# Attention scores from three bf16 parts: one 96-row contraction in place of three fp32r rows of parts

## The chip, the cores and the metric

The kernel runs on one NeuronCore of a Trainium2 chip. Its engines are named as in the profile: PE (TensorE, matrix products), PEld (its weight loads), DVE (VectorE), ACT (ScalarE), POOL (GpSimd) and SP (SyncE, which only issues transfers here). The metric is the device time of one execution in microseconds.

## The reference

One transformer layer on x of 4 batches x 256 tokens x 512 features: `x + attention(layernorm(x)) + experts(layernorm(x))`. The attention has 32 heads of 16 features and 8 key/value groups:

```
scores = einsum('bhqd,bhkd->bhqk', q, k)          # causal, then softmax(scores / 4)
ctx    = einsum('bhqk,bhkd->bhqd', weights, v)
out    = ctx @ Wo + bo
```

The groups are laid out so that batch b takes its keys from groups 2b and 2b+1 of all four batches: step g of a batch works on group 2b + g//4 and the keys of batch g%4, for four heads. The experts are 16 of width 256, the best 4 by a sigmoid gate for each token, and a shared one beside them.

## The kernel before

The work of the experts is cut into 47 slots of 128 gathered rows. Attention is cut into 4 sequences (one a batch) of 8 steps g. `BESIDE` says which slots lie beside which step; steps 0, 3, 5 and 7 have two slots, the others one. All engines' orders are written out by hand and joined by semaphores.

The order on PE within step g: `scores(b, g)` (three products of 512 columns, keys by queries, with a row for minus the maximum, so that the exponent needs no bias); for g < 4 `project` (queries of the next batch); then for each slot `rows_transpose`, `z_transpose` of the slot before, `gate_up` (12 products), in the first slot `scores_for_max` of the step four further on, `down` of the slot before (6 products), and `weighted` of the step before. After step 7 comes `output_projection`.

`scores_for_max` makes the scores a first time, queries by keys, only to find each row's maximum: for two query tiles `qt` x 4 heads one product of 256 key columns, and a product of the identity with a mask for every two heads. It fills PSUM banks 0 to 3. DVE takes the maxima from there (`maxima`, line 799), PE transposes them into bank 3 (`maxima_transpose`), ACT copies them out and sends them with a DMA into one row of `q_pack` (`minus_maxima`).

To keep fp32 accuracy, queries and keys are split into a high part (ACT, `high_part`, line 451) and a low part (DVE, `low_part`, line 655), both fp32r, in `stage`. They go to DRAM (`q_parts`, `k_parts`) and come back laid out by head. `pack_half(eng, half, b)` issues six DMAs for half of the heads: three times 16 rows of keys of 4 KB each and three times 16 rows of queries for 16 heads, each row in pieces of 1 KB. Half 0 lies in partitions 0 to 47, half 1 in 64 to 111, with the maximum's row behind. For the next batch half 0 is packed from ACT's queue at g = 4, half 1 after the copies of `context_evac`. For the first batch SP packs both. PE waits for `packed[half]` before the `scores_for_max` of step 4 (half 0 of the next batch) and of step 0 (half 1 of this one).

Of the kernel before, what the change touches and what calls it, by code (L numbers as in the profile page):

```python
# [23 lines left out]
F32 = mybir.dt.float32  # L24
# [8 lines left out]
P = 128  # L33
# [22 lines left out]
VG = G * HD + NE  # L56
QROWS = 3 * HD
VCOL = 3 * HD + 1
# [20 lines left out]
def block_program(nc, x, wqk, wvg, wo, bo, ebias, wexp, out):  # L79
    table = nc.dram_tensor("slot_table", [P, NCOL * 2], F32, kind="Internal").ap()  # L80

    xn_rows = nc.dram_tensor("xn_rows", [NTOK + P, D], F32, kind="Internal").ap()
    q_parts = nc.dram_tensor("q_parts", [QF * P, 2, T], F32, kind="Internal").ap()
    k_parts = nc.dram_tensor("k_parts", [P, 2, NTOK], F32, kind="Internal").ap()

    ctx = ExitStack()
    with ctx:
# [18 lines left out]

        stage = sb("stage", [P, 2, QF, T], F32R)
# [34 lines left out]
        wvg_sb = plo_f[:, 0:KD * VG].rearrange("p (k n) -> p k n", k=KD)  # L142
        negm = sb("negm", [P, 2, QT, H // 2], F32)
        negmT = sb("negmT", [QT * H // 2, P], F32R)
        den = sb("den", [P, QT * REP], F32)
# [3 lines left out]

        ctxT = stage[:, 0, :, :].rearrange("p f t -> p (f t)").bitcast(F32).rearrange("p (a k n) -> p a k n", a=QT, k=KD)  # L150

# [28 lines left out]
        def sems(names):  # L180
# [11 lines left out]
        w_ready, w_high, w_low = (w_ready_high_low[i:i + 2] for i in (0, 2, 4))  # L192
        (proj_ps, hi_done, lo_done, ones_set, max_ps, negm_done, nmT_ps, nmT_sb, nm_in, st_ps, exp_done, masked,
         hi16_done, lo16_done, pv_ps, csum_done, ctx_done, ct_ps, ct_sb, wo_ps, att_sb, att_out, k_out, stored) = sems(
            "proj_ps hi_done lo_done ones_set max_ps negm_done nmT_ps nmT_sb nm_in st_ps exp_done masked "
            "hi16_done lo16_done pv_ps csum_done ctx_done ct_ps ct_sb wo_ps att_sb att_out k_out stored")
# [23 lines left out]
        def pack_half(eng, half, b):  # L220

            for row, (kpart, qpart) in enumerate(((0, 0), (1, 0), (0, 1))):
                base = 64 * half + HD * row
                eng.dma_start(k_pack[base:base + HD, :, :].rearrange("r c t -> r (c t)").bitcast(F32),
                              k_parts[2 * HD * b + half * HD:2 * HD * b + (half + 1) * HD, kpart, :]).then_inc(packed[half], 16)
                eng.dma_start(q_pack[base:base + HD, :, :].bitcast(F32),
                              q_parts[half * T:(half + 1) * T, qpart, :].rearrange("(h r) t -> r h t", r=HD)
                              ).then_inc(packed[half], 16)

        @block.sync  # L230
        def _(sp):
# [20 lines left out]
            for c in range(B):  # L252
                sp.wait_ge(lo_done, c + 1)
                sp.dma_start(k_parts[:, :, c * T:(c + 1) * T], stage[:, :, c, :].bitcast(F32)).then_inc(k_out, 16)
            for f in range(QF):
                sp.wait_ge(lo_done, B + f + 1)
                sp.dma_start(q_parts[f * P:(f + 1) * P], stage[:, :, f, :].bitcast(F32)).then_inc(parts_out[f], 16)
            for part, cols in enumerate(PARTS):
# [3 lines left out]
            for half in range(2):  # L262
                for f in (2 * half, 2 * half + 1):
                    sp.wait_ge(parts_out[f], 16)
                pack_half(sp, half, 0)
# [165 lines left out]
        def _(act):  # L431
# [17 lines left out]
            def high_part(n, f, src):  # L449
                act.wait_ge(proj_ps, n + 1)  # L450
                S(stage[:, 0, f, :], src, ACT.Copy).then_inc(hi_done, 1)

# [77 lines left out]
            def minus_maxima(idx, half):  # L530

                act.wait_ge(nmT_ps, idx + 1)
                S(negmT[:, :], psum[0:QT * H // 2, 3, 0:P], ACT.Copy).then_inc(nmT_sb, 1)
                act.wait_ge(nmT_sb, idx + 1)
                for qt in range(QT):
                    act.dma_start(q_pack[64 * half + QROWS:64 * half + QROWS + 1, :, qt * P:(qt + 1) * P].bitcast(F32),  # L536
                                  negmT[qt * H // 2:(qt + 1) * H // 2, :].bitcast(F32)).then_inc(nm_in, 16)

# [27 lines left out]
            def sequence(b, last):  # L566
                for g in range(G):
                    if g == 4 and not last:

                        for f in (0, 1):  # L570
                            act.wait_ge(parts_out[f], 16 * b + 32)
                        pack_half(act, 0, b + 1)
# [3 lines left out]
                    for j in BESIDE[g]:  # L576
# [8 lines left out]
                        if j == BESIDE[g][0] and g < QF and not last:  # L585

                            act.wait_ge(lo_done, QF * b + (B + QF + g + 1))
                            act.dma_start(q_parts[g * P:(g + 1) * P], stage[:, :, g, :].bitcast(F32)).then_inc(parts_out[g], 16)
                        if not (last and j == SPS - 1):
                            down_high(s)  # L590
                        y_evac(b, j)
                if not last:
                    for f in range(QF):
                        act.wait_ge(parts_out[f], 16 * b + 32)
                context_evac(b)
# [7 lines left out]
        def _(dve):  # L603
# [10 lines left out]
            dve.sem_inc(att_sb, 1)  # L614
            own.did(V.memset(k_pack[32:64, :, :].bitcast(F32), 1.0))
            own.did(V.memset(k_pack[96:128, :, :].bitcast(F32), 1.0))
            own.did(V.memset(v_pack[:, :, :, 3 * HD:VCOL + 1], 1.0))
# [98 lines left out]
            dve.wait_ge(lo_done, 1)  # L716
            V.memset(negm[:, :, :, :], 0.0).then_inc(ones_set, 1)

# [75 lines left out]
            def maxima(m, g):  # L794

                for qt in range(QT):
                    dve.wait_ge(max_ps, QT * m + qt + 1)
                    s_ = psum[:, 2 * qt:2 * qt + 2, :].rearrange("p a (r n) -> p (a r) n", r=2)[:, :, 0:(qt + 1) * P]
                    V.tensor_reduce(negm[:, g // 4, qt, REP * (g % 4):REP * (g % 4) + REP], s_, AX.X, ALU.max,  # L799
                                    negate=True).then_inc(negm_done, 1)  # L800

            for n in range(NT):
# [100 lines left out]
        def _(pe):  # L903
# [79 lines left out]
            def scores_for_max(b, m, g, lo_count=None):  # L983

                lo = 64 * (g // 4)
                if lo_count is not None:
                    pe.wait_ge(lo_done, lo_count)
                for qt in range(QT):
                    for pr in range(2):
                        dst = 2 * qt + pr  # L990
                        for r in range(2):
                            MM(psum[:, dst, r * T:(r + 1) * T],  # L992
                               q_pack[lo:lo + QROWS, REP * (g % 4) + 2 * pr + r, qt * P:(qt + 1) * P],
                               k_pack[lo:lo + QROWS, g % 4, :], start=r == 0, stop=False, skip_group_check=True)
                        last = MM(psum[:, dst, :].rearrange("p (r n) -> p r n", r=2)[:, :, qt * P:(qt + 1) * P],  # L995
                                  ident_b[:, :], mask_b[:, :].rearrange("p (a n) -> p a n", a=1).broadcast_to([P, 2, P]),
                                  start=False, stop=True, skip_group_check=True)
                    last.then_inc(max_ps, 1)

            def maxima_transpose(steps, half):  # L1000
                pe.wait_ge(negm_done, 2 * steps)
                TR(psum[0:QT * H // 2, 3, 0:P], negm[:, half, :, :].rearrange("p a h -> p (a h)"),
                   ident[:, :]).then_inc(nmT_ps, 1)
# [26 lines left out]
            def scores(b, g, max_steps):  # L1030

                lo, h0 = 64 * (g // 4), REP * (g % 4)
                pe.wait_ge(exp_done, G * b + g + 1)
                pe.wait_ge(negm_done, 2 * max_steps)
                if g % 4 == 0:
                    pe.wait_ge(nm_in, 32 * (2 * b + g // 4 + 1))
                if g == 0:
                    pe.wait_ge(att_sb, QT * b + 1)
                rows = slice(lo, lo + QROWS + 1)
                for pr in range(2):  # L1040
                    MM(psum[:, pr, :], k_pack[rows, g % 4, 0:P], q_pack[rows, h0 + 2 * pr:h0 + 2 * pr + 2, :],  # L1041
                       start=True, stop=True)
                MM(psum[:, 2, :], k_pack[rows, g % 4, P:T], q_pack[rows, h0:h0 + REP, P:T],  # L1043
                   start=True, stop=True).then_inc(st_ps, 1)
# [131 lines left out]
```

## Time and profile before

| | |
|---|---|
| median of 3 runs | 623.25 us (622.0 to 625.77) |
| the profiled execution | 623.68 us |
| its span | 621.9 us |
| granted PE clock, mean | 0.924 of 2.4 GHz |
| PE busy | 522.4 us, 84% |
| DVE, ACT, POOL busy | 344.6, 261.4, 257.5 us |

The span is the time from the first to the last instruction of the profiled execution; 1.8 us of its time lie around it. Busy shares are of the span. PE's busy time counts its instructions with their way through the array, so that close ones overlap; how far apart they start says more than how long one is.

### The profile page before, as it was taken

Reading aid. Unit: us, or ns where it says so; the run is one execution under the profiler, and the core shown is the slowest. Engines: PE = TensorE matmul, PEld = TensorE weight load, DVE = VectorE, ACT = ScalarE, POOL = GpSimd, SP = SyncE. Lnnn points to the kernel's source line nnn. Section 1 sums busy time; section 2 is a strip of 40 time slices with the busy share of each in tenths; the row PEclk is TensorE's granted clock in tenths of the full one; section 3 lists DMA queues with packets and bytes.
Section 4 is the critical chain, followed back from the end, with each engine's and each line's share of the span. In section 5 each row is a group of like instructions: output and inputs, shape, how many; then the busy total and the mean of one; then the engine's idle time right before and its main releaser. Section 6 shows DMA issues by size and latency. Waiting matters only on the chain.

```text
span 621.9 us, 10056 instructions
## 1 busy us (share of the span) xinstructions
PE 522.4 (84%) x2920; PEld 375.8 (60%) x2920; DVE 344.6 (55%) x581; ACT 261.4 (42%) x385; POOL 257.5 (41%) x239
## 2 busy tenths in 40 slices
PE   1985998899949998999669879997699889989971
PEld 1874675677736674677546656775466646667740
DVE  7198455456725592656638953667175625856420
ACT  1541121554532463644627532646345324644610
POOL 3004772344432443653325842453536424454310
PEclk9997799599977999999869999999789999999967
DMA  7639944354392359742867657636923393333322
GB/s 302 261 108 206 237 120 119 123 153 103 70 198 53 69 138 216 192 97 69 164 175 208 183 117 114 180 73 190 183 69 69 71 128 72 52 61 70 44 34 34
DMA packets 36604, 79.67 MB, mean 128 GB/s; under 512 B 5361, under 2 KB 16881, under 8 KB 34113
## 3 DMA queue, kind: packets, MB, share of 16 engines
q0 software_dynamic: 12992, 27.62, 23.9%
q1 hardware_dynamic: 14304, 42.17, 22.1%
q10 hardware_dynamic: 9248, 9.18, 8.9%
q8 instruction: 27, 0.44, 0.3%
q14 instruction: 33, 0.26, 0.1%
HBM read 54.09 MB, written 24.72 MB: 127 GB/s over the span
## 4 chain that ended last, share of the span: by engine, by line
PE 65%; DMA 9%; issue 8%; DVE 8%; ACT 4%; ACTq 3%; SPq 1%; POOL 0%; DVEq 0%
PE psum L966 30%; PE psum L992 9%; DMA q_pack<-q_parts 8%; PE psum L1073 5%; PE psum L995 4%; PE psum L927 4%; PE psum L1083 3%; PE psum L1041 3%; PE psum L1057 3%; ACT wsplit L481 2%; PE psum L976 2%; DMA xn<-x 1%; DVE negm L799 1%; PE psum L1043 1%; ACTq L536 1%
## 5 line engine op out<-in xcount | busy, mean ns | idle before, releaser
L966 PE MATMUL psum<-wsplit,xgT 128*128 (+1 forms) x660 | 175.8, 417 | 2.7 <-DVE xgT L710 2.7
L387 POOL DMA_INDIRECT out<-ysb,tab x48 | 80.2, 1672 | 169.6 <-ACT ysb L514 163.7
L966 PEld LDWEIGHTS psum<-wsplit,xgT 128*128 128x128 f32 x660 | 126.5, 198 | 30.5 <-issue 3.0
L966 PE MATMUL psum<-wsplit,zT 128*128 (+1 forms) x336 | 98.0, 430 | 5.7 <-DVE zT L791 5.7
L992 PE MATMUL psum<-k_pack,q_pack 48*128 48x256 f32 x256 | 67.9, 347 | 25.0 <-DMA q_pack<-q_parts 25.0
L799 DVE TENSOR_REDUCE negm<-psum 128x4 f32<-128x512 f32 x64 | 60.1, 955 | 33.3 <-PE psum L995 33.3
L966 PEld LDWEIGHTS psum<-wsplit,zT 128*128 128x128 f32 x336 | 65.2, 204 | 21.3 <-issue 8.7
L992 PEld LDWEIGHTS psum<-k_pack,q_pack 48*128 48x128 f32 x256 | 40.6, 199 | 49.4 <-issue 39.2
L514 ACT ACTIVATE ysb<-psum,tab 128x512 f32<-128x512 f32 x48 | 32.8, 684 | 85.9 <-PE psum L966 84.8
L553 ACT ACTIVATE xn<-psum 128x1536 f32<-128x1536 f32 x32 | 46.5, 1452 | 52.2 <-PE psum L1043 46.9
L367 POOL DMA_INDIRECT xg<-xn_rows,tab x47 | 50.7, 1080 | 26.5 <-issue 9.2
L826 DVE TENSOR_TENSOR xgT<-psum,xgT 128x512 fp32r<-128x512 f32 x47 | 32.4, 688 | 51.7 <-ACT xgT L477 51.4
L853 DVE TENSOR_TENSOR plo<-xn,phi 128x1536 f16<-128x1536 f32 x32 | 59.3, 1854 | 1.0
L468 ACT ACTIVATE th<-psum 128x256 f32<-128x256 f32 x55 | 21.2, 385 | 89.9 <-PE psum L966 84.4
L392 POOL TENSOR_TENSOR wsplit<-wraw,wsplit (+1 forms) x16 | 37.9, 2366 | 48.1 <-ACT wsplit L481 48.1
L376 POOL TENSOR_SCALAR_AFFINE_SELECT xn<-xn 128x512 f32<-128x512 f32 x64 | 49.7, 887 | 16.6 <-ACT xn L553 16.6
L481 ACT ACTIVATE wsplit<-wraw (+1 forms) x48 | 49.1, 1061 | 8.6 <-issue 8.4
L352 POOL DMA_INDIRECT slot_table<-pair,tpos_i x32 | 33.0, 1030 | 46.8 <-DVE tpos_i L741 37.4
L559 ACT ACTIVATE phi<-xn 128x1536 f16<-128x1536 f32 x32 | 47.4, 1482 | 7.3 <-POOL xn L376 7.3
L776 DVE SCALAR_TENSOR_TENSOR zh<-th,psum 128x256 f32<-128x256 f32 x55 | 23.1, 419 | 44.8 <-ACT th L468 44.4
L831 DVE TENSOR_TENSOR wsplit<-wraw,wsplit (+1 forms) x32 | 39.7, 1282 | 4.2 <-ACT wsplit L481 4.1
L1083 PE MATMUL psum<-ident,xg 128*128 128x128 f32 x188 | 31.1, 291 | 12.4 <-issue 12.0
(149 smaller groups left out, 648.1 us busy)
## 6 DMA issues: line engine op xcount, KB each, us to landing
wraw<-wexp SPq DMA_DIRECT2D x17, 1024.0 KB, 6.8
wraw<-wexp SPq DMA_DIRECT2D x17, 512.0 KB, 4.4
q_pack<-q_parts ACTq DMA_DIRECT2D x18, 256.0 KB, 7.8
q_parts<-stage ACTq DMA_DIRECT2D x12, 256.0 KB, 2.5
xn<-x SPq DMA_DIRECT2D x4, 512.0 KB, 5.2
xn_rows<-xn SPq DMA_DIRECT2D x8, 256.0 KB, 7.2
ctxs<-x SPq DMA_DIRECT2D x8, 256.0 KB, 3.0
out<-ctxs SPq DMA_DIRECT2D x8, 256.0 KB
```

The costliest lines, as they stand in the source:

```text
L367: nc.gpsimd.indirect_dma_start(out=xg[:, par, :], out_offset=None, in_=xn_rows, in_offset=rows_of(s)).then_inc(xg_in[par], 16)
L376: nc.gpsimd.affine_select(out=block_, in_=block_, compare_op=ALU.is_ge, fill=0.0, base=0, pattern=[[0, REP], [1, P]], channel_multiplier=- ...
L387: nc.gpsimd.indirect_dma_start(out=out, out_offset=rows_of(s), in_=ysb[:, par, :], in_offset=None, compute_op=ALU.add).then_inc(y_out[par] ...
L481: S(wsplit[:, place, 0, cols], wraw[:, place, cols], ACT.Copy).then_inc(w_high[part], 1)
L553: S(pexp[:, g % 2, :], psum[:, 0:3, :].rearrange("p a n -> p (a n)"), ACT.Exp, scale=SCALE).then_inc(exp_done, 1)
L559: S(phi[:, g % 2, :], pexp[:, g % 2, :], ACT.Copy).then_inc(hi16_done, 1)
L799: V.tensor_reduce(negm[:, g // 4, qt, REP * (g % 4):REP * (g % 4) + REP], s_, AX.X, ALU.max, negate=True).then_inc(negm_done, 1)
L831: V.tensor_tensor(wsplit[:, place, 1, HALVES[half]], wraw[:, place, HALVES[half]], wsplit[:, place, 0, HALVES[half]].bitcast(F32), ALU.sub ...
L853: V.tensor_tensor(plo[:, g % 2, :], pexp[:, g % 2, :], phi[:, g % 2, :], ALU.subtract).then_inc(lo16_done, 1)
L966: last = MM(dst, lhs(a, k), split_weights(place, w, c), start=m == 0, stop=m == len(products) - 1)
L992: MM(psum[:, dst, r * T:(r + 1) * T], q_pack[lo:lo + QROWS, REP * (g % 4) + 2 * pr + r, qt * P:(qt + 1) * P], k_pack[lo:lo + QROWS, g % 4, ...
L1083: last = TR(psum[:, XT, k * P:(k + 1) * P], xg[:, par, k * P:(k + 1) * P], ident[:, :])
```

## The change

High and low fp32r parts become three bf16 parts. Their six products that matter, `TERMS`, are stacked in one contraction of 96 rows: the first part of the queries lies there three times (beside the three parts of the keys), the second twice, the third once. The maximum takes two more rows (`MROWS`), a bf16 part and its remainder. `q_pack` and `k_pack` hold all heads in partitions 0 to 97, half 1 behind half 0 in the free dimension.

```diff
-        q_pack = sb("q_pack", [P, H // 2, T], F32R)
-        k_pack = sb("k_pack", [P, B, T], F32R)
+        q_pack = sb("q_pack", [P, H, T], BF16)
+        k_pack = sb("k_pack", [P, G, T], BF16)
...
-    q_parts = nc.dram_tensor("q_parts", [QF * P, 2, T], F32, kind="Internal").ap()
-    k_parts = nc.dram_tensor("k_parts", [P, 2, NTOK], F32, kind="Internal").ap()
+    q_parts = nc.dram_tensor("q_parts", [B, 3, HD, H, T], BF16, kind="Internal").ap()
+    k_parts = nc.dram_tensor("k_parts", [3, G, HD, NTOK], BF16, kind="Internal").ap()
...
         def pack_half(eng, half, b):
 
-            for row, (kpart, qpart) in enumerate(((0, 0), (1, 0), (0, 1))):
-                base = 64 * half + HD * row
-                eng.dma_start(k_pack[base:base + HD, :, :].rearrange("r c t -> r (c t)").bitcast(F32),
-                              k_parts[2 * HD * b + half * HD:2 * HD * b + (half + 1) * HD, kpart, :]).then_inc(packed[half], 16)
-                eng.dma_start(q_pack[base:base + HD, :, :].bitcast(F32),
-                              q_parts[half * T:(half + 1) * T, qpart, :].rearrange("(h r) t -> r h t", r=HD)
-                              ).then_inc(packed[half], 16)
+            heads = slice(H // 2 * half, H // 2 * (half + 1))
+            groups = slice(G // 2 * half, G // 2 * (half + 1))
+            first = 0
+            for part, times in ((0, 3), (1, 2), (2, 1)):
+                rows = slice(HD * first, HD * (first + times))
+                eng.dma_start(k_pack[rows, groups, :].rearrange("r c t -> r (c t)"),
+                              k_parts[0:times, 2 * b + half, :, :].rearrange("c r n -> (c r) n") if times == 1 else
+                              k_parts[0:times, 2 * b + half, :, :]).then_inc(packed[half], 16)
+                src = q_parts[b, part:part + 1, :, heads, :].rearrange("a r h t -> a r (h t)")
+                eng.dma_start(q_pack[rows, heads, :].rearrange("r h t -> r (h t)"),
+                              src.broadcast_to([times, HD, H // 2 * T])).then_inc(packed[half], 16)
+                first += times
+
+        def q_rows(b, f, part):
+
+            return q_parts[b, part, :, P // HD * f:P // HD * (f + 1), :].rearrange("r h t -> h r t")
...
-                            act.dma_start(q_parts[g * P:(g + 1) * P], stage[:, :, g, :].bitcast(F32)).then_inc(parts_out[g], 16)
+                            for c in range(3):
+                                act.dma_start(q_rows(b + 1, g, c), parts[:, c, g, :]).then_inc(parts_out[g], 16)
...
             def low_part(n, f, src):
                 dve.wait_ge(hi_done, n + 1)
-                V.tensor_tensor(stage[:, 1, f, :], src, stage[:, 0, f, :].bitcast(F32), ALU.subtract).then_inc(lo_done, 1)
+                if n:
+                    dve.wait_ge(lo_done, n)
+                op(V.tensor_tensor(rest, src, parts[:, 0, f, :], ALU.subtract))
+                op(V.tensor_copy(parts[:, 1, f, :], rest))
+                V.tensor_tensor(parts[:, 2, f, :], rest, parts[:, 1, f, :], ALU.subtract).then_inc(lo_done, 1)
...
+                if g % 4 == 3:
+                    dve.wait_ge(negm_done, QT * (m + 1))
+                    whole, remainder = (negm[:, g // 4, c].rearrange("p h q -> p (h q)") for c in range(MROWS))
+                    op(V.tensor_copy(negm_b[:, :], whole))
+                    V.tensor_tensor(remainder, whole, negm_b[:, :], ALU.subtract).then_inc(negm_split, 1)
...
                 for qt in range(QT):
-                    for pr in range(2):
-                        dst = 2 * qt + pr
-                        for r in range(2):
-                            MM(psum[:, dst, r * T:(r + 1) * T],
-                               q_pack[lo:lo + QROWS, REP * (g % 4) + 2 * pr + r, qt * P:(qt + 1) * P],
-                               k_pack[lo:lo + QROWS, g % 4, :], start=r == 0, stop=False, skip_group_check=True)
-                        last = MM(psum[:, dst, :].rearrange("p (r n) -> p r n", r=2)[:, :, qt * P:(qt + 1) * P],
-                                  ident_b[:, :], mask_b[:, :].rearrange("p (a n) -> p a n", a=1).broadcast_to([P, 2, P]),
+                    keys = (qt + 1) * P
+                    for r in range(REP):
+                        MM(psum[:, qt * (1 + r // 2), (r % (REP // (qt + 1))) * keys:(r % (REP // (qt + 1)) + 1) * keys],
+                           q_pack[0:QROWS, REP * g + r, qt * P:(qt + 1) * P], k_pack[0:QROWS, g, 0:keys],
+                           start=r % (REP // (qt + 1)) == 0, stop=False, skip_group_check=True)
+                    for half in range(qt + 1):
+                        heads = REP // (qt + 1)
+                        last = MM(psum[:, qt + half, :].rearrange("p (r n) -> p r n", r=heads)[:, :, qt * P:(qt + 1) * P],
+                                  ident_b[:, :], mask_b[:, :].rearrange("p (a n) -> p a n", a=1).broadcast_to([P, heads, P]),
                                   start=False, stop=True, skip_group_check=True)
```

Besides: `scores` takes rows 0 to 97 of both packs, in bf16, with the same three products. `parts_out[f]` is waited for at 48 in place of 16. In the first batch SP issues the same three DMAs for each of the four blocks of queries. `minus_maxima` copies 64 rows in place of 32 and sends them with one DMA (two rows of 32 pieces of 256 B) in place of two. `maxima_transpose` waits for `negm_split`. In `scores_for_max` the first query tile is now given only its own 128 keys, and both tiles together fill banks 0 to 2.

## Rows read from the trace of the kernel before

**Rows 1.** the page, busy time by engine

```profile
PE 522.4 (84%) x2920; PEld 375.8 (60%) x2920; DVE 344.6 (55%) x581; ACT 261.4 (42%) x385; POOL 257.5 (41%) x239
```

**Rows 2.** the page, chain that ended last, by line

```profile
PE psum L966 30%; PE psum L992 9%; DMA q_pack<-q_parts 8%; PE psum L1073 5%; PE psum L995 4%; PE psum L927 4%; PE psum L1083 3%; PE psum L1041 3%; PE psum L1057 3%; ACT wsplit L481 2%; PE psum L976 2%; DMA xn<-x 1%; DVE negm L799 1%; PE psum L1043 1%; ACTq L536 1%
```

**Rows 3.** busy time in four stretches (us, count), clock, DMA share, GB/s

```profile
148.00:161.00 13.00, 13.00 (x83) 9.78 (x82) 7.93 (x14) 6.05 (x10) 5.77 (x7) 1.00 0.37 77
175.00:187.00 12.00, 5.23 (x19) 3.98 (x19) 1.86 (x4) 5.01 (x6) 5.12 (x5) 0.69 1.07 215
237.00:245.00 8.00, 7.12 (x17) 2.98 (x17) 1.38 (x2) 0.30 (x1) 2.88 (x2) 1.00 1.05 167
245.00:256.00 11.00, 10.66 (x51) 7.74 (x51) 6.31 (x10) 7.93 (x11) 4.94 (x5) 1.00 0.94 194
```

**Rows 4.** chain of waits in order, one step: start us, us, what

```profile
480.24 0.66 PE psum L1041 x2
...
484.86 0.43 PE psum L992 x2
485.29 0.21 PE psum L995
...
487.44 1.40 PE psum L966 x6
488.84 0.61 PE psum L1057 x24
```

**Rows 5.** timeline of PE at the routing: start us, us, line

```profile
42.91 0.38 PE L947 MATMUL psum<-mask,ones_b 128*128 128x112 bf16 x7
```

**Rows 6.** timeline of DVE in one step of the sequence

```profile
214.57 0.42 DVE L781 SCALAR_TENSOR_TENSOR zz<-zh,psum 128x256 f32<-128x256 f32 x1
214.99 0.69 DVE L799 TENSOR_REDUCE negm<-psum 128x4 f32<-128x512 f32 x1
216.28 1.23 DVE L799 TENSOR_REDUCE negm<-psum 128x4 f32<-128x1024 f32 x1 [0.59 <-PE psum L995]
```

**Rows 7.** timeline of DVE before the first packing

```profile
36.16 0.23 DVE L674 CAST mask<-xn 128x128 bf16<-128x128 f32 x1
...
38.56 0.42 DVE L655 TENSOR_TENSOR stage<-psum,stage 128x256 fp32r<-128x256 f32 x1
```

**Rows 8.** waits: us in total, times, longest

```profile
PE psum L992 <- DMA q_pack<-q_parts: 25.0, 4, 8.3
```

**Rows 9.** bytes moved, 40 slices of 46 to 66 us

```profile
GB/s 164 340 344 260 240 229 344 311 360 377 320 401 393 379 123 107 125 92 109 129 129 135 125 86 121 143 123 143 86 123 119 133 158 86 92 123 137 131 131 90
```

**Rows 10.** the page, DMA queue of SP and issues with us to landing

```profile
q1 hardware_dynamic: 14304, 42.17, 22.1%
...
wraw<-wexp SPq DMA_DIRECT2D x17, 1024.0 KB, 6.8
...
q_pack<-q_parts ACTq DMA_DIRECT2D x18, 256.0 KB, 7.8
q_parts<-stage ACTq DMA_DIRECT2D x12, 256.0 KB, 2.5
```

**Rows 11.** SP queue, load of the first expert and first packing

```profile
46.39 1.11 SPq L259 DMA_DIRECT2D wraw<-wexp  x2
47.96 0.34 SPq L224 DMA_DIRECT2D k_pack<-k_parts  x1
```

**Rows 12.** PE at the first scores after that packing

```profile
63.39 0.76 PE L992 MATMUL psum<-k_pack,q_pack 48*128 48x256 f32 x2 [5.64 <-DMA q_pack<-q_parts]
```

**Rows 13.** ACT queue, packing of the lower half

```profile
173.11 0.38 ACTq L224 DMA_DIRECT2D k_pack<-k_parts  x1
```

**Rows 14.** PE, the scores that wait for it

```profile
186.92 0.76 PE L992 MATMUL psum<-k_pack,q_pack 48*128 48x256 f32 x2 [6.77 <-DMA q_pack<-q_parts]
```

**Rows 15.** ACT queue, packing of the upper half

```profile
236.58 0.33 ACTq L224 DMA_DIRECT2D k_pack<-k_parts  x1
```

**Rows 16.** PE, the first scores that need it

```profile
251.17 0.50 PE L992 MATMUL psum<-k_pack,q_pack 48*128 48x256 f32 x2
```

More of the change, by code:

```diff
@@ L56 @@
 VG = G * HD + NE
-QROWS = 3 * HD
+TERMS = ((0, 0), (0, 1), (0, 2), (1, 0), (1, 1), (2, 0))
+QROWS = len(TERMS) * HD
+MROWS = 2
 VCOL = 3 * HD + 1
@@ L450, in high_part @@
                 act.wait_ge(proj_ps, n + 1)
-                S(stage[:, 0, f, :], src, ACT.Copy).then_inc(hi_done, 1)
+                S(parts[:, 0, f, :], src, ACT.Copy).then_inc(hi_done, 1)
             for n in range(B + QF):
@@ L532, in minus_maxima @@
                 act.wait_ge(nmT_ps, idx + 1)
-                S(negmT[:, :], psum[0:QT * H // 2, 3, 0:P], ACT.Copy).then_inc(nmT_sb, 1)
+                S(negmT[:, :], psum[0:MROWS * QT * H // 2, 3, 0:P], ACT.Copy).then_inc(nmT_sb, 1)
                 act.wait_ge(nmT_sb, idx + 1)
-                for qt in range(QT):
-                    act.dma_start(q_pack[64 * half + QROWS:64 * half + QROWS + 1, :, qt * P:(qt + 1) * P].bitcast(F32),
-                                  negmT[qt * H // 2:(qt + 1) * H // 2, :].bitcast(F32)).then_inc(nm_in, 16)
+                act.dma_start(q_pack[QROWS:QROWS + MROWS, H // 2 * half:H // 2 * (half + 1), :]
+                              .rearrange("p h (q c) -> p (h q) c", q=QT),
+                              negmT[:, :]).then_inc(nm_in, 16)
             minus_maxima(0, 0)
@@ L587, in sequence @@
                             act.wait_ge(lo_done, QF * b + (B + QF + g + 1))
-                            act.dma_start(q_parts[g * P:(g + 1) * P], stage[:, :, g, :].bitcast(F32)).then_inc(parts_out[g], 16)
+                            for c in range(3):
+                                act.dma_start(q_rows(b + 1, g, c), parts[:, c, g, :]).then_inc(parts_out[g], 16)
                         if not (last and j == SPS - 1):
@@ L614, in _ @@
             dve.sem_inc(att_sb, 1)
-            own.did(V.memset(k_pack[32:64, :, :].bitcast(F32), 1.0))
-            own.did(V.memset(k_pack[96:128, :, :].bitcast(F32), 1.0))
+            own.did(V.memset(k_pack[QROWS:P, :, :], 1.0))
             own.did(V.memset(v_pack[:, :, :, 3 * HD:VCOL + 1], 1.0))
@@ L1000, in maxima_transpose @@
             def maxima_transpose(steps, half):
-                pe.wait_ge(negm_done, 2 * steps)
-                TR(psum[0:QT * H // 2, 3, 0:P], negm[:, half, :, :].rearrange("p a h -> p (a h)"),
+                pe.wait_ge(negm_split, steps // 4)
+                TR(psum[0:MROWS * QT * H // 2, 3, 0:P], negm[:, half].rearrange("p c h q -> p (c h q)"),
                    ident[:, :]).then_inc(nmT_ps, 1)
@@ L1030, in scores @@
             def scores(b, g, max_steps):
-                lo, h0 = 64 * (g // 4), REP * (g % 4)
+                h0 = REP * g
                 pe.wait_ge(exp_done, G * b + g + 1)
@@ L1035, in scores @@
                 if g % 4 == 0:
-                    pe.wait_ge(nm_in, 32 * (2 * b + g // 4 + 1))
+                    pe.wait_ge(nm_in, 16 * (2 * b + g // 4 + 1))
                 if g == 0:
                     pe.wait_ge(att_sb, QT * b + 1)
-                rows = slice(lo, lo + QROWS + 1)
+                rows = slice(0, QROWS + MROWS)
                 for pr in range(2):
-                    MM(psum[:, pr, :], k_pack[rows, g % 4, 0:P], q_pack[rows, h0 + 2 * pr:h0 + 2 * pr + 2, :],
+                    MM(psum[:, pr, :], k_pack[rows, g, 0:P], q_pack[rows, h0 + 2 * pr:h0 + 2 * pr + 2, :],
                        start=True, stop=True)
-                MM(psum[:, 2, :], k_pack[rows, g % 4, P:T], q_pack[rows, h0:h0 + REP, P:T],
+                MM(psum[:, 2, :], k_pack[rows, g, P:T], q_pack[rows, h0:h0 + REP, P:T],
                    start=True, stop=True).then_inc(st_ps, 1)
```

32 lines of the change are left out of this document (17 added, 15 removed).

## The prediction

> **What bounds the kernel now.** I read the busy times first: PE is busy for 84% of the span and nobody else for more than 55% [rows 1]. Then the chain that ended last: PE's lines lead it, experts (L966) by far, the scores for the maximum (L992, L995) with some 13% together, and one transfer stands out with 8%, the packing of the queries [rows 2]. Then the stretches of one batch: PE has no gap at all from 148 to 161 us, but from 175 to 187 it works 5.2 of 12 us, at a granted clock of 0.69 (a mean of its two levels, 1.2 and 2.4 GHz), while transfers are as busy as they can be [rows 3]. So the kernel is bound by PE, broken by the waits for the packing. The change makes PE's part cheaper, and deals the packing out anew; both have to be priced.
>
> **PE, removed.** In the chain a pair of L992 products takes 0.43 us and the mask product behind it 0.21, so one product starts about 0.215 us after another, though 256 columns at 2.4 GHz are only 0.107 us [rows 4]. Four such triples are the `scores_for_max` of a step: 484.86 to 487.44, 2.58 us. The new one has four products of 128 columns, one mask of 512, four products of 256 and two masks of 256: 2,560 columns, 1.07 us at 2.4 GHz. How close bf16 products follow one another I bound by two rows. Seven bf16 products with 448 columns (64 each, 0.027 us) are through in 0.38 us with the passage of the last, so they follow one another within 0.054 us, at most 0.027 more than their columns [rows 5]. Against that, the bf16 mask product behind an fp32r one keeps 0.21 [rows 4]. With the first the new step takes 1.1 to 1.4 us (up to 1.47 saved, 47 us over 32 steps), with the second about 2.4 (0.2 saved, 6 us). I take the first, since after the change the neighbours are bf16 as in that row.
>
> On this the Trainium skill ("TensorE: Matmul & The Clock Gate", Weight-path perf modes) says that weights of 128 columns load in a fast way if their type isn't fp32, which would turn the 0.215 us into a pace set by columns. The trace agrees where bf16 follows bf16 (0.054 us [rows 5]) and doesn't show it for the mask (0.21 [rows 4]). By the rule the step gives its 47 us, by the mask's row 6.
>
> The three score products (0.66 us for two) stay at 512 columns, 0.213 us at best [rows 4]; I give them 1 us in all.
>
> **How much of 47 us arrives.** DVE is next in line. After the gating (to 214.99) it takes the two maxima, 0.69 and 1.23 us; the second starts at 216.28 only because PE comes late [rows 6]. With a faster PE it would start at 215.7 and end at 216.9, so it gains 0.6 us where PE gains 1.47; PE then has `down` and `weighted` (1.40 + 0.61 us) as cover [rows 4], which takes up most of the difference. I take 1.05 us a step. In the twelve steps g < 4 of the first three batches ACT also issues three transfers for one (two more of about 0.5 us) ahead of the evacuation for which PE waits in a step with two slots: in steps 0 and 3 of those batches, six in all, I leave 0.3 us. In the four early steps beside the shared expert nothing stands behind PE: 1.47 each. So 6 + 2 + 22 x 1.05 + 1 = 32 us off.
>
> **Splitting, added.** A low part was one 0.42 us subtraction on DVE; now it is two and a cast, which by 0.23 us for 128 elements I put at 0.31 [rows 7]: with its waits 0.75 us more. Eight stand on the DVE chain before the first packing, +6 us there; twelve more stand in the sequence, where behind them DVE's low parts of the gathered rows are queued, for which PE waits only at the next slot's `gate_up`, and DVE is half idle (+2 us, with ACT's issues; without that cover it would be 9 us on DVE and 13 on ACT). The two small operations that split the maxima (8 times some 0.4 us) are covered by `down`, `weighted` and the next transposes; were they late, PE's `maxima_transpose` would hold `gate_up` behind it by as much. The maxima's own transfer is one for two, 64 short pieces of 256 B: bounds from -0.6 us (one issue) to +2 each time, I take 0.
>
> **The packing.** PE now waits 25 us in four places for it, up to 8.3 [rows 8]. A half is 960 KB, before and after. Before, each of its six transfers has sixteen rows on both sides, which sixteen engines can share. After, the large ones have an outer index on the source of 3 and of 2 (the repeated copies), and only 3 or 2 shares are equal. No row shows such a transfer. One end: all sixteen engines still carry it. The other: three and two engines do, the same first ones. Then the first engine gets 128 KB of the first part of the queries, 128 KB of the second, 8 of the third, and 32 + 32 + 2 of the keys: 330 KB (338 kB) where it had 60. I take this end, since nothing in the order 3 x 16 offers a split in sixteen.
>
> The Trainium skill states it as a rule ("DMA: Bandwidth & Descriptors", Why a DMA increments its semaphore by 16 and not by 1): the number of engines is the largest up to 16 that divides the slowest dimension of both sides, and its Rules for kernel authors name a leading zero-stride broadcast as a case. By it the packing gets 3 and 2 engines; without it the sum ends lower by what the second rival gives.
>
> What one engine carries: the best slices with rows of 8 KB reach 401 GB/s, a sixteenth is 25; in the packing with its pieces of 1 KB all move only some 125 GB/s [rows 9]. That is why the loss isn't fivefold: the new rows are 8 KB. The other bound is the SP queue's mean, 42.17 MB in 22.1% of 16 x 621.9 us, 19 GB/s [rows 10].
>
> - First batch. The load of the first expert (1.5 MB, 98 kB per engine) is issued at 46.4 and packing at 48.0 [rows 11]; with DVE's 6 us they stand at 52.6 and 54.2. The first engine then has 98 + 338 kB, 17.4 us, and with 2 us to land (a 256 KB store takes 2.5 [rows 10]) and one more for the longer queue of stores the half is there at 73.4 in place of 63.4 [rows 12]: +10, of which 6 are DVE's (bounds +8.6 and +15).
> - Lower half of the next batch, three times: issued at 173.1 [rows 13], PE starts at 186.9 after 6.8 us of waiting [rows 14]. Beside it the stretch moves 215 GB/s x 12 us less the 0.98 MB of the packing, 1.6 MB or 100 kB per engine [rows 3]. 438 kB are 17.5 us, with landing 19.6: 192.7, +5.8 each, 17 us (bounds 1.7 and 11 each).
> - Upper half, three times: issued at 236.6 [rows 15], first used at 251.2 without a wait [rows 16]. 167 x 8 and 194 x 11 give 2.5 MB beside the packing to 256 us, of which some 130 kB per engine fall in its time [rows 3]: 468 kB, 18.7 + 2 us, ready at 257.3: +6.1 each, 18 us (bounds 0.9 and 12). A new idle stretch of that length lowers the granted clock as the old one did (0.69 [rows 3]): 5 us for three.
>
> **The sum**, against the profiled execution's 623.7 us (0.4 above the median, so the same): +10 +17 +18 +5 +2 -32 = +20, about 644 us. With the low bounds and PE's full 48 us: 592. With the high ones (15 + 33 + 36 + 22 + 5, and 7 saved): 728.
>
> **Rivals.**
> 1. PE's gain wins. Few engines do carry the packing, but one alone runs at 25 GB/s or more beside idle neighbours, other transfers yield, and ACT and DVE follow PE. Landing 15.5 us after the issue costs 1.7 and 0.9 us in place of 5.8 and 6.1, and 40 of 48 us arrive: 623.7 + 9 + 8 + 2 - 40 = 603, up to 630 for the milder form. For it: 401 GB/s was reached with all sixteen reading. Against: DVE's 0.6 us.
> 2. All sixteen engines carry it. With rows of 8 KB 0.98 MB need 2.5 us of transfer in place of 7.8 at 125 GB/s, so each of the four waits shrinks by some 5 us: 623.7 + 6 - 20 - 32 + 2 = 580.
> 3. bf16 products keep the pace of 0.215: 6 + 1 us saved in place of 32, 669 us. The mask's row speaks for it [rows 4], the seven products against [rows 5].
> 4. The first engines are so full that experts' weights come late as well, and PE waits for `gate_up` too: from the point where they hold more than the 127 us of a batch allow it would run away, but 2 x 338 kB are only 27 us of them; a few late loads of 5 to 10 us each give 690 and more.
> That the work is not done as it says I see no room for: the same slots, steps and reductions remain.
>
> **Chances.** My forecast, 632 to 667: 0.45. Rival 1: 0.25 (0.15 faster, 0.1 within 1%). Rival 2: 0.1. Rival 3: 0.1. Rival 4: 0.1. One per cent, 6 us, is about what a measurement of this kernel can tell from no change. So faster 0.25, same 0.1, slower 0.65. The range that leaves out rival 2 and the far end of 4 is 598 to 690.
>
> **What would show it.** Right: six `q_pack` transfers a half of which those of 384 and 256 KB take 15 to 20 us to land; PE idle before the new L992 by 12 us at step 4, and newly by some 6 us at step 0 of batches 1 to 3; products of 256 columns starting 0.11 us apart; the step's scores in 1.1 us; DVE's second maximum right behind the first. Wrong: landings of 5 to 8 us and no wait at step 0 (rival 2), or 15 us with short waits (rival 1); starts 0.2 us apart (rival 3); PE idle before `gate_up` for weights (rival 4). Most likely to be mis-sized is the rate of a single engine, on which both packing terms hang.

## The result and the profile after

The change made the kernel slower: a median of 680.3 us against 625.5 us before (both of ten runs), ratio 1.087 with an interval of 1.083 to 1.091. The forecast was 644 us, with a range up to 690.

The page of the kernel after has, in order, the busy times, then the DMA queues of SP and ACT (packets, MB, share of 16 engines), then the chain that ended last by engine.

```profile
PE 480.3 (71%) x2888; PEld 352.3 (52%) x2888; DVE 361.6 (53%) x636; ACT 260.2 (38%) x385; POOL 258.9 (38%) x239
...
q1 hardware_dynamic: 14004, 41.65, 18.2%
q10 hardware_dynamic: 6828, 8.39, 4.0%
...
PE 36%; DMA 19%; issue 12%; DVE 11%; ACTq 7%; ACT 6%; POOL 4%; SPq 2%; DVEq 1%; POOLq 0%
```

PE is busy 42 us less than in [rows 1], and the span is 55.7 us longer: 677.6 in place of 621.9. The chain goes through transfers for 19% of it, through the packing of the queries for 15% where [rows 2] had 8%.

What PE waited for, in total, times and longest (us):

```profile
PE psum L1014 <- DMA q_pack<-q_parts: 80.7, 5, 22.3
...
PE psum L990 <- DVE zT L810: 18.1, 10, 8.7
...
PE psum L1014 <- issue: 14.6, 2, 8.0
...
PE psum L990 <- DVE xgT L729: 8.3, 1, 8.3
```

The first row answers to [rows 8]: 80.7 us where 25.0 were. The 14.6 under "issue" belong to it, as the timeline of PE shows. These are the places where the new scores for the maximum start late, with the idle time before them; the first is that of [rows 12], the second that of [rows 14]:

```profile
79.67 0.58 PE L1014 MATMUL psum<-k_pack,q_pack 96*128 96x128 bf16 x4 [14.80 <-DMA q_pack<-q_parts]
```
```profile
214.38 0.58 PE L1014 MATMUL psum<-k_pack,q_pack 96*128 96x128 bf16 x4 [15.26 <-DMA q_pack<-q_parts]
```
```profile
284.18 0.58 PE L1014 MATMUL psum<-k_pack,q_pack 96*128 96x128 bf16 x4 [6.54 <-issue]
```

Two more like the second follow (358.68 us after 22.3 us, 504.37 after 19.4) and two more like the third (430.49 after 8.0, 570.81 after 8.9). So the lower half's packing costs 57.0 us of idle PE where it cost 19.4, and the upper half's 23.5 where it cost none, as in [rows 16].

ACT's queue starts the lower half's packing at 191.41 us, which answers to [rows 13]. It lands at 214.4, 23.0 us later; the other two take 28.1 and 24.3. What moves meanwhile, in the view of [rows 3]:

```profile
196.00:203.00 7.00, 3.12 (x11) 2.17 (x9) 1.86 (x4) 5.01 (x6) 2.88 (x4) 0.89 0.75 202
203.00:214.00 11.00, 0.00 (x0) 0.00 (x0) 0.00 (x0) 0.00 (x0) 1.66 (x1) 0.56 0.16 59
```

and in 40 slices of 195 to 214 us, GB/s:

```profile
GB/s 293 108 125 160 267 280 276 47 69 73 69 194 220 297 375 388 185 112 86 69 60 78 73 78 52 47 47 65 56 52 52 52 52 52 52 52 52 56 39 0
```

From 203 us on PE, DVE and ACT stand still, and from 208 to 213.5 the transfers move 52 GB/s in slice after slice. The queues' packets (count, MB, share of 16 engines' time), first from the first issue to the landing, 191.4 to 214.4, then from 208 to 214:

```profile
q1 hardware_dynamic: 288, 1.57, 19.5%
q0 software_dynamic: 311, 0.79, 18.4%
q10 hardware_dynamic: 274, 0.99, 11.6%
```
```profile
q10 hardware_dynamic: 47, 0.28, 11.5%
```

q10 is ACT's queue, which carries the packing, q1 is SP's (here an expert's weights), q0 POOL's (the gathers and scatters). In the tail q10 is alone, and 11.5% of sixteen engines' time is 1.8 engines: the picture of two engines at 26 GB/s each. This is the packing on few engines.

PE's step is as cheap as forecast. The chain of waits in order (start us, us, what), to compare with the four triples from 484.86 to 487.44 in [rows 4]:

```profile
223.92 0.24 PE psum L1014 x4
224.16 0.22 PE psum L1019
224.38 0.44 PE psum L1014 x4
224.82 0.22 PE psum L1019 x2
225.04 1.41 PE psum L990 x6
```

Together 1.12 us in place of 2.58: four products of 128 columns in 0.24, four of 256 in 0.44.

### The profile page after: what moved, and what is told of

It is laid out like the page before. It is cut to its first block, busy times and chain, and to the rows that moved or that the text cites. A ratio compares the mean times of both kernels' runs of the same rounds, so it can differ in the third digit from the quotient of the medians.

```text
span 677.6 us, 10088 instructions
## 1 busy us (share of the span) xinstructions
PE 480.3 (71%) x2888; PEld 352.3 (52%) x2888; DVE 361.6 (53%) x636; ACT 260.2 (38%) x385; POOL 258.9 (38%) x239
## 4 chain that ended last, share of the span: by engine, by line
PE 36%; DMA 19%; issue 12%; DVE 11%; ACTq 7%; ACT 6%; POOL 4%; SPq 2%; DVEq 1%; POOLq 0%
PE psum L990 20%; DMA q_pack<-q_parts 15%; PE psum L1097 4%; ACT wsplit L496 3%; DMA out<-ctxs 2%; PE psum L1014 2%; DVE negm L818 2%; PE psum L1107 2%; PE psum L951 2%; POOL wsplit L407 2%; PE psum L1081 2%; PE psum L1065 2%; ACTq L604 2%; POOL xn L391 1%; ACTq L232 1%
## 5 line engine op out<-in xcount | busy, mean ns | idle before, releaser
L990 PE MATMUL psum<-wsplit,zT 128*128 (+1 forms) x336 | 102.8, 447 | 18.1 <-DVE zT L810 18.1
L1014 PE MATMUL psum<-k_pack,q_pack 96*128 96x128 bf16 (+1 forms) x256 | 36.4, 272 | 96.2 <-DMA q_pack<-q_parts 80.7
L818 DVE TENSOR_REDUCE negm<-psum 128x4 f32<-128x512 f32 x64 | 58.7, 951 | 72.2 <-PE psum L1019 72.2
L990 PEld LDWEIGHTS psum<-wsplit,zT 128*128 128x128 f32 x336 | 67.7, 212 | 37.1 <-issue 22.9
L529 ACT ACTIVATE ysb<-psum,tab 128x512 f32<-128x512 f32 x48 | 32.8, 684 | 125.3 <-PE psum L990 110.4
L1014 PEld LDWEIGHTS psum<-k_pack,q_pack 96*128 96x128 bf16 x256 | 22.0, 106 | 112.8 <-issue 108.2
L382 POOL DMA_INDIRECT xg<-xn_rows,tab x47 | 49.3, 1049 | 41.4 <-DMA tab<-slot_table 24.8
L850 DVE TENSOR_TENSOR xgT<-psum,xgT 128x512 fp32r<-128x512 f32 x47 | 32.4, 689 | 52.6 <-ACT xgT L492 47.5
L391 POOL TENSOR_SCALAR_AFFINE_SELECT xn<-xn 128x512 f32<-128x512 f32 x64 | 53.1, 985 | 15.5 <-ACT xn L568 15.4
L483 ACT ACTIVATE th<-psum 128x256 f32<-128x256 f32 x55 | 21.2, 385 | 93.8 <-PE psum L990 91.2
```

The lines of the kernel that those rows point to most:

```text
L382: nc.gpsimd.indirect_dma_start(out=xg[:, par, :], out_offset=None, in_=xn_rows, in_offset=rows_of(s)).then_inc(xg_in[par], 16)
L391: nc.gpsimd.affine_select(out=block_, in_=block_, compare_op=ALU.is_ge, fill=0.0, base=0, pattern=[[0, REP], [1, P]], channel_multiplier=- ...
L818: V.tensor_reduce(negm[:, g // 4, 0, REP * (g % 4):REP * (g % 4) + REP, qt], s_, AX.X, ALU.max, negate=True).then_inc(negm_done, 1)
L990: last = MM(dst, lhs(a, k), split_weights(place, w, c), start=m == 0, stop=m == len(products) - 1)
L1014: MM(psum[:, qt * (1 + r // 2), (r % (REP // (qt + 1))) * keys:(r % (REP // (qt + 1)) + 1) * keys], q_pack[0:QROWS, REP * g + r, qt * P:(q ...
```

## The experiments

Each ratio is to the kernel before, run on the same chip.

**e1 and e13: the same packing, rows outermost.** Each half still takes six transfers with the same bytes in the same rows of 8 and 2 KB. Only the order changes: of the part with three copies, feature row r and copy c lie in partition 3r + c in place of 16c + r (2r + c with two copies), for queries and keys alike, so that both sides begin with a multiple of 16.

```diff
-                              k_parts[0:times, 2 * b + half, :, :].rearrange("c r n -> (c r) n") if times == 1 else
-                              k_parts[0:times, 2 * b + half, :, :]).then_inc(packed[half], 16)
-                src = q_parts[b, part:part + 1, :, heads, :].rearrange("a r h t -> a r (h t)")
+                              k_parts[0:times, 2 * b + half, :, :].rearrange("c r n -> r c n")).then_inc(packed[half], 16)
+                src = q_parts[b, part:part + 1, :, heads, :].rearrange("a r h t -> r a (h t)")
...
-                              src.broadcast_to([times, HD, H // 2 * T])).then_inc(packed[half], 16)
+                              src.broadcast_to([HD, times, H // 2 * T])).then_inc(packed[half], 16)
```

> The same six transfers for each half, with the same bytes and rows of the same size, but with the 16 feature rows outermost and the copies inside (row 3r + copy in place of 16 copy + r). Theory A (the outer count of 3 or 2 leaves the packing to 3 or 2 engines): PE's waits for the packing fall from 95 us to under 15, the store of the first output no longer waits 15 us, the stretch of 52 GB/s disappears; 677.6 - 80 - 15, with a few us back where others become last: 590 to 600 us. Theory B (the packing is slow for another reason: the same DRAM rows read three times, or ACT's queue filled by 36 stores for 12): all that stays, 670 to 680 us.

> e1 again word for word, as the neighbour of e11 and e12: 0.935 to 0.945 of before.

Measured: 593.0 us, ratio 0.941 (0.933 to 0.949), and on another chip 592.2 us, 0.951 (0.945 to 0.957). Against the change's 1.087 the order of one dimension is worth some 87 us, and turns a loss of 9% into a gain of 5 to 6. From the second of these runs, e13: PE's waits, and the packing of the lower half in the first sequence (ACT's queue, PE, and GB/s in 40 slices of 172 to 182 us):

```profile
PE psum L1013 <- DMA q_pack<-q_parts: 18.8, 4, 6.8
...
PE psum L999 <- ACT ysb L528: 9.2, 7, 3.5
...
PE psum L989 <- DVE xgT L728: 8.3, 1, 8.3
```
```profile
166.19 0.65 ACTq L232 DMA_DIRECT2D k_pack<-k_parts  x1
```
```profile
177.41 0.38 PE L1013 MATMUL psum<-k_pack,q_pack 96*128 96x128 bf16 x4 [3.33 <-DMA q_pack<-q_parts]
```
```profile
GB/s 66 123 164 147 287 90 221 303 139 205 262 156 311 344 246 303 303 205 279 385 360 426 393 426 279 49 66 16 0 0 0 0 0 0 0 0 0 0 0 0
```

The half lands 11.2 us after its first issue, in place of 23.0 (the other two after 13.4 and 12.2, in place of 28.1 and 24.3), the slices just before it stand at 360 to 426 GB/s, and no long tail of 52 is left. In four places PE waits 18.8 us (25.2 in e1), in place of 95, which is more than the 15 expected. Theory A holds; the same DRAM rows are still read three times and ACT's queue is as full, so B falls.

**e2: rows outermost in the lower half alone.** The diff is that of e1 under `if half == 0`.

> Rows outermost in the lower half's packing alone, the upper half as in the change. Theory A: the waits before step 4 (15, 22 and 19 us) and the first one (15 us) go, those before step 0 of the later batches (6.5, 8.0 and 8.9 us) stay, and so does the first store's: about 677.6 - 60 = 615 to 625 us. Theory B: no change, 670 to 680 us. If the halves share one backlog rather than each paying its own, it comes out near 600.

Measured: 632.8 us, ratio 1.008 (1.004 to 1.012). The lower half is worth 8% or some 50 us, the upper half, from here to e1, another 6 to 7% or some 40. The expected 615 to 625 was short by ten, and the waits say where: of those that were to go, 71.8 us in the change, 21.2 stayed (5.8 at the first scores, then 3.5, 5.7 and 6.3, about what the kernel before has there), the upper half's rose from 23.5 to 28.6, and the one behind the first store from 8.7 to 12.0.

**e5: SP packs the first upper half later.** In the change as it is:

```diff
-            for half in range(2):
-                for f in (2 * half, 2 * half + 1):
-                    sp.wait_ge(parts_out[f], 48)
-                pack_half(sp, half, 0)
+            for f in (0, 1):
+                sp.wait_ge(parts_out[f], 48)
+            pack_half(sp, 0, 0)
...
                     load_base(t + 2)
+                if t == 1:
+                    for f in (2, 3):
+                        sp.wait_ge(parts_out[f], 48)
+                    pack_half(sp, 1, 0)
```

> The change as it is, but SP issues the first packing of the upper half only after the second base load, behind the first two stores of the output. Theory A, with the first store queued behind both halves on the first engines: the store lands in some 3 us in place of 15.8 and PE's 8.7 us before the down product shrink, 665 to 672 us. Rival: the wait only moves, since the third base load and the table then stand behind the same transfer; 677 to 682 us.

Measured: 684.7 us, ratio 1.088 (1.079 to 1.097): no gain, the rival. The queue of SP in the change, and then in this run (start us, us, line):

```profile
85.27 0.34 SPq L292 DMA_DIRECT2D out<-ctxs  x1
101.09 0.33 SPq L255 DMA_DIRECT2D ctxs<-x  x1
```
```profile
85.31 0.34 SPq L291 DMA_DIRECT2D out<-ctxs  x1
87.37 0.33 SPq L255 DMA_DIRECT2D ctxs<-x  x1
```
```profile
118.62 2.90 PE L993 MATMUL psum<-wsplit,zT 128*128 128x512 f32 x6 [10.13 <-DVE zT L813]
```

SP loads the next base (L255) only once the store (L292 or L291) has landed. In the change that takes 15.8 us, here 2.1, so the mechanism was read rightly. But the loads and stores behind the packing then meet it: the store issued at 97.2 us frees the next load only at 112.6, and PE idles 10.1 us before a later `down`, where the change has 8.7 before an earlier one. The first scores start at 79.70 us here and at 79.67 in the change.

**e3 and e10: e1 with the packing issued a step earlier; e4: the kernel before with that.** The last reader of a half is `scores` of step 3 or 7, so ACT can issue the packing behind that step's exponent. For e3 and e10, which are one kernel (against the change; both also have e1's packing):

```diff
-                    if g == 4 and not last:
-
-                        for f in (0, 1):
-                            act.wait_ge(parts_out[f], 48 * (b + 2))
-                        pack_half(act, 0, b + 1)
                     numerators(b, g)
+                    if g % 4 == 3 and not last:
+                        for f in (0, 1) if g == 3 else range(QF):
+                            act.wait_ge(parts_out[f], 48 * (b + 2))
+                        pack_half(act, g // 4, b + 1)
...
                 context_evac(b)
-                if not last:
-                    pack_half(act, 1, b + 1)
```

> As e1, and each half's packing is issued one step earlier, right behind the exponent of the step whose scores read that half last (g = 3 and g = 7) in place of g = 4 and the end of the sequence. e1 still waits 25 us in four places. Theory: the three waits inside the sequences (some 19 us) are a question of when ACT issues, and go: 0.941 of before becomes 0.91 to 0.92. Rival: the transfers then meet the experts' weights and ACT's queue is held 4 us longer in the middle of a step, so that PE waits elsewhere: 0.93 to 0.95.

> The kernel before with the same earlier packing and nothing else. Theory: its three waits inside the sequences (19 us) go, and some of the low clock behind them: 0.96 to 0.97. Against e3 it tells what bf16 is worth once neither kernel waits for the packing: if the step's 1.47 us arrive as in e1, e3 lies 35 us under this. Rival: without the waits PE was the later one anyway, 0.99.

Measured: e3 580.6 us, 0.930 (0.922 to 0.938); e4 599.8 us, 0.960 (0.953 to 0.967). The kernel before gains 4% from it, 24 us, more than the 19 us of waits; the mean granted clock rises too, from 0.924 to 0.947, which fits. With bf16 the gain on e1 is 1 to 2%, and 0.930 (0.935 in e10) is the rival's figure, not the theory's 0.91 to 0.92. e3 lies 19 us under e4 on the same chip, where 35 were expected: even so, only part of what the step saves arrives. In both PE waits for the packing only once more, in the first stage (3.4 us in e3, 4.4 in e4).

**e8: the kernel before with the first tile's own keys only.** Of the change only this part, in fp32r: four products of 128 columns and one mask for query tile 0, banks 0 to 2, and the view of `maxima` to match.

```diff
-                    for pr in range(2):
-                        dst = 2 * qt + pr
-                        for r in range(2):
+                    keys = (qt + 1) * P
+                    for r in range(REP):
...
-                               k_pack[lo:lo + QROWS, g % 4, :], start=r == 0, stop=False, skip_group_check=True)
+                           k_pack[lo:lo + QROWS, g % 4, 0:keys],
+                           start=r % (REP // (qt + 1)) == 0, stop=False, skip_group_check=True)
```

> The kernel before, fp32r, with one thing of the change: the first query tile gets only its own 128 keys, banks 0 to 2. Theory A: fp32r products start 0.21 us apart whatever their columns, so that only one mask product of 0.2 us a step goes, and bf16 is what brings the rest: 5 us, 0.99. Theory B: the columns set the pace and dropping half of the keys is most of the gain: 0.6 us a step, 15 to 19 us, 0.97. Theory C: fp32r with 128 columns runs at the rate of fp32: slower, 1.01 to 1.03.

Measured: 609.4 us, ratio 0.977 (0.970 to 0.983). Theory B, at its lower end: 14 us for the 15 to 19. The step in its chain, at the full clock like the other two:

```profile
262.00 0.59 PE psum L991 x4
262.58 0.32 PE psum L997
262.90 0.67 PE psum L991 x4
263.57 0.33 PE psum L997 x2
```

1.90 us from 262.00 to 263.90 in place of 2.58. An fp32r product of 256 columns now starts 0.167 us after the one before, where it took 0.215 between masks, and one of 128 columns 0.147. So 0.68 of the 1.47 us that the change saves a step need no bf16.

**e9: the kernel before with both edits**, the diffs of e4 and e8.

> The kernel before, fp32r, with both of the cheap edits: earlier packing (0.960 alone) and the first tile's own keys (0.977 alone). If they add up, 0.937 to 0.94. Against the bf16 kernel with earlier packing, run beside it (0.93), it tells what the three bf16 parts themselves are worth: theory, PE's step of 1.1 us against 1.9 is worth 20 us by PE but DVE's splitting and ACT's stores take most of it back, so the two lie within 1%. Rival: bf16 is ahead by over 2%.

> The kernel of e3 again, word for word, beside e9 on one chip and with more rounds: 0.93 of before if nothing differs between the days and chips, 0.92 to 0.94 with what the intervals allow. By the theory e9 comes within 1% of it, by the rival it lies over 2% ahead.

Measured on one chip: e9 581.8 us, 0.9325 (0.927 to 0.938); e10, the bf16 kernel, 582.6 us, 0.935 (0.928 to 0.942). They are the same, within the 1% that these runs can tell. Three bf16 parts gain nothing over fp32r once both kernels pack early and drop the unused keys. By PE's step alone (1.12 us against 1.90, 32 times) e10 would be 25 us ahead, as an estimate; but all of PE's waits together, from the same view, are 100.1 us in e10 (95.8 in e3) and 73.2 in e9, so about as much goes into waiting for others. e9 is also the fastest kernel here that computes all of the reference, together with e3.

**e6, e7, e11, e12: what the parts cost beside the packing.** All start from e1. e6 makes the low part with one subtraction and leaves the third parts at zero. e7 makes ACT's 36 stores of queries twice, the second into a spare tensor. e11 stores only the first parts of later batches and packs the second and third from the first batch's. e12 is both e11 and e6. The output of e6, e11 and e12 is therefore not the reference's. The core of each:

```diff
e6, e12:
-                op(V.tensor_tensor(rest, src, parts[:, 0, f, :], ALU.subtract))
-                op(V.tensor_copy(parts[:, 1, f, :], rest))
-                V.tensor_tensor(parts[:, 2, f, :], rest, parts[:, 1, f, :], ALU.subtract).then_inc(lo_done, 1)
+                V.tensor_tensor(parts[:, 1, f, :], src, parts[:, 0, f, :], ALU.subtract).then_inc(lo_done, 1)
e7:
+                            for c in range(3):
+                                act.dma_start(q_rows(b + 1, g, c, q_spare), parts[:, c, g, :]).then_inc(parts_out[g], 16)
e11, e12:
-                            for c in range(3):
-                                act.dma_start(q_rows(b + 1, g, c), parts[:, c, g, :]).then_inc(parts_out[g], 16)
+                            act.dma_start(q_rows(b + 1, g, 0), parts[:, 0, g, :]).then_inc(parts_out[g], 16)
...
-                src = q_parts[b, part:part + 1, :, heads, :].rearrange("a r h t -> r a (h t)")
+                src = q_parts[0 if part else b, part:part + 1, :, heads, :].rearrange("a r h t -> r a (h t)")
```

> As e1, but the low part is one subtraction again: it leaves out the third parts, which are zero. Prices the splitting. Forecast's term: 6 us of DVE's chain before the first packing and 2 us later, so 0.941 becomes 0.928. Rival: DVE's chain is covered by the transfers behind it, 0.94 as e1.

> As e1, with each of the 36 stores of queries from ACT's queue made twice, the second into a spare tensor. It doubles the suspected cost of the issues: theory, ACT is late for the evacuation in the steps with two slots and the store adds nothing where there is one, +1 to +2 us for each of the 12 steps g < 4 whose issues lie ahead of a wait of PE's, 12 to 20 us in all: 0.96 to 0.975 where e1 had 0.941. Rival: ACT has the time (busy 44%), 0.94 to 0.945.

> As e1, but in the sequences ACT stores only the first part of the queries; the second and third parts of the later batches are packed from those of the first batch. 24 of the 36 stores are gone, the packing moves the same bytes. Theory after e7: each issue of 0.6 us lies in front of something that PE waits for, so 24 are worth 10 to 15 us: 0.92 where e1 beside it has 0.94. Rival: only the doubled queue hurt and the first 36 were free: as e1.

> As e11, and the low part is one subtraction (third parts zero, as in e6). If both costs add up, 6 to 8 us under e11, 0.905 to 0.91; that is the change with the packing dealt out and without what the third part costs. If DVE and ACT cover each other, as e11.

Measured: e6 583.4 us, 0.934 (0.928 to 0.940). e7 614.0 us, 0.983 (0.974 to 0.992). On one chip e13 592.2 us, 0.951 (0.945 to 0.957); e11 583.0 us, 0.933 (0.929 to 0.937); e12 576.0 us, 0.922 (0.919 to 0.926). So the splitting costs 7.0 us (e11 to e12), and e6 alone, seen on another chip, doesn't contradict it. PE's wait for `xgT`, 8.3 us in e13 and e11, is 3.1 in e6 and e12: that is most of it. The 24 stores that the change adds cost 9.2 us (e13 to e11), give or take some 4 by the two intervals, 0.38 each. Doubling all 36 costs 3 to 4%, 20 to 26 us, more than was expected, and its waits show the place. The waits of ACT and of PE in e7, and then ACT's timeline in one step:

```profile
ACT ysb L529 <- issue: 42.8, 12, 4.9
...
PE psum L1002 <- ACT ysb L529: 20.3, 12, 5.1
```
```profile
145.30 2.30 ACTq L604 DMA_DIRECT2D q_parts<-stage  x3
147.63 1.82 ACTq L606 DMA_DIRECT2D q_spare<-stage  x3
150.82 0.69 ACT L529 ACTIVATE ysb<-psum,tab 128x512 f32<-128x512 f32 x1 [4.04 <-issue]
```

The issues hold ACT's queue for 0.6 to 0.8 us each (1.82 and 2.30 us for three), and the evacuation behind it (L529) starts late, for which PE's transpose (L1002) waits 20.3 us. The same pair stood at 2.2 us before, 9.2 in e13 and 4.0 in e11.

## Why the prediction was wrong

The direction and the mechanism were right, few engines and PE waiting for them; the size wasn't: +20 us forecast, +55.7 in the profiled executions. The terms that failed are those of the packing, above all the lower half's, 17 us for 37.6. By stages, from the starts of the four sequences' first scores (115.1, 244.9, 378.3, 506.7 us before; 137.1, 271.6, 416.5, 556.9 after):

| term | forecast | measured |
|---|---|---|
| up to the first scores for the maximum | +10 | 79.7 - 63.4 = +16.3 |
| from there to the first sequence | -6 | 57.4 - 51.7 = +5.7 |
| waits for the lower half | +17 | 57.0 - 19.4 = +37.6 |
| waits for the upper half | +18 | +23.5 |
| all else in the sequences | -19 | -27.4 |
| sum | +20 | +55.7 |

The four sequences are 134.5, 144.9, 140.4 and 120.7 us long in place of 129.8, 133.4, 128.4 and 115.2, together 33.7 more; the last row is this less the waits. Its forecast is 26 us saved (32 less the 6 of the early steps), less 5 for the clock and 2 for ACT and DVE; it came out 8 us better, and no run takes that row apart.

- **Few engines.** Right, shown by e1 and e2. The Trainium skill's rule ("DMA: Bandwidth & Descriptors", Why a DMA increments its semaphore by 16 and not by 1) agrees with the traces here: with 3 and 2 as outer counts on one side the tail runs at 52 GB/s (the change), with 16 and 48 or 32 it doesn't exist (e13). In the change's tail 1.8 of sixteen engines' time is used. Rival 2, all sixteen engines, falls for the change, and describes e1: 580 was worked out, 592 to 593 measured.
- **The failed step: "438 kB are 17.5 us, with landing 19.6".** The lower half's term rests on it, and the other packing terms on sums like it. The rate of an engine was right, 26 GB/s for 25. But the lower half landed after 23.0, 28.1 and 24.3 us. What the queues show mis-sized is the traffic beside it: 1.6 MB, 100 kB per engine, had been read from a stretch of 12 us of the kernel before. From first issue to landing the queues of SP and POOL moved 2.36 MB in the first sequence (the rows above), and 3.94 and 2.62 in the next two: 148, 246 and 164 kB per engine, if it is spread evenly. With 338 kB and 25 GB/s that is an estimate of 19.4, 23.4 and 20.1 us, with 2 to land 21.4, 25.4 and 22.1. Since a longer wait also lets more traffic in, part of this is effect and not cause. The last 1.6 to 2.7 us of each are open; in the first sequence ACT's six issues took 4.5 us, and by 195.0 only 0.01 MB of ACT's queue had moved. Which engine moved what, the views don't show.
- **The term of the first batch** was short too: first issue at 56.4 us for 54.2, and 23.3 us from there to PE's scores for the 19.2 of the forecast (whose sum, 52.6 + 17.4 + 2 + 1, gives 73.0 and not 73.4). Why those 4 us more, no run shows: e5, which has other loads directly behind the lower half in place of the upper one, starts these scores at the same time.
- **The stage after it** lacked a queue. SP's queue also carries the stores and loads of the shared expert's output. The first store landed after 15.8 us, behind two halves in whose tail (88 to 101 us) all transfers together move some 50 GB/s, and the base load, DVE's sum and PE's `down` waited one for the other: 8.7 us of PE. I had named who waits for the packing, not who queues behind it. e5 shows that moving the packing moves the wait.
- **The upper half** was near: waits of 6.5, 8.0 and 8.9 us for 6.1 each.
- **PE's step** was right: 1.12 us for 1.1, the first bound of the two. Rival 3 falls. The second maximum follows the first directly, as forecast (1.74 us for both in the chain).
- **Splitting** was right: PE's wait for `xgT` grew from 2.7 to 8.3 us, 5.6 for the 6 of the forecast, and is 3.1 without the third part; e12 gives 7.0 in all for 6 plus a part of 2.
- **ACT's stores** were somewhat mis-sized. The forecast had them in part of the 2 us and as a lost gain in six steps with two slots (0.3 us in place of 1.05, 4.5 in all), otherwise covered. They cost 9.2 (e11), and e7 and e11 show them in front of the evacuation.
- **Rival 1**, PE's gain wins, had the price of one engine right and the traffic beside it wrong. **Rival 4**, weights late, isn't needed: no wait of PE for weights stands among its waits, and those for DVE's `zT`, which grew from 5.7 to 18.1 us, have 8.7 from the store.

## What to carry to other kernels

When a transfer's access pattern changes, write down the outermost count of both sides before its bytes: here the copies of a broadcast stood outermost, and one reordering at no cost was worth 87 us of 680. Take the traffic beside a slow transfer over its whole new length, not from the shorter stretch of before, and price it by what queues behind it and by the queue that waits for it to land, not by its first reader alone. And test the parts of a change of data type one by one: fewer columns and an earlier issue, both free in fp32r, gave as much as the best bf16 kernel here.

## What the runs showed of the hardware that I had not expected

fp32r products of 256 columns start 0.215 us apart when every third is a bf16 mask product with other rows of weights, and 0.167 us apart in runs of four (e8); with 128 columns it is 0.147. In bf16 it is 0.11 and 0.06 us in the change's chain.
